# Self-attention of a fused decoder: where the early values' products stand in TensorE's order

### What is the reference?

```python
H, HK, HD, DM = 64, 8, 64, 128
q = (x @ Wq.T + bq).reshape(B, S, H, HD).transpose(0, 2, 1, 3)
k = (x @ Wk.T + bk).reshape(B, S, HK, HD).transpose(0, 2, 1, 3)
v = (x @ Wv.T + bv).reshape(B, S, HK, HD).transpose(0, 2, 1, 3)
...
scores = jnp.einsum('bhqd,bhkd->bhqk', q, k) * scale
scores = jnp.where(allowed[None, None], scores, neg)           
logits = jnp.concatenate([scores, sink], axis=-1)
probs = jax.nn.softmax(logits, axis=-1)[..., :-1]
o = jnp.einsum('bhqk,bhkd->bhqd', probs, v)
...
return o @ Wo.T + bo
```

### What does the change do?

In TensorE's program, step `u` calls `weigh_early(u - 3)` ahead of `score(u)` instead of behind it. The waits inside both functions are as they were. No other engine's program is changed.

```diff
                 for u in range(N + STEPS):
                     what = other_work(u)
+                    if 0 <= u - V_LAG < N:
+                        weigh_early(u - V_LAG)
                     if u < N:
                         score(u)
                     if u == T_LAG:
                         wait_freed(pe, ("v", 0, 0))
-                    if 0 <= u - V_LAG < N:
-                        weigh_early(u - V_LAG)
                     if 0 <= u - T_LAG < N:
                         transpose_probs(u - T_LAG)
```

### Where does the old version spend its time?

How to read it: one execution, slowest core, us unless ns; L and a number is a source line. 1 busy time by engine, 2 the same in 40 slices (tenths; PEclk the granted TensorE clock), 3 DMA queues, 4 the chain that set the end, 5 groups by cost and what they waited for, 6 DMA issues and landing times. The chain is left out here.

```text
span 1568.2 us, 60518 instructions; the slowest of 8 cores (1559.6 to 1568.2 us)
## 1 busy us (share of the span) xinstructions
PE 1405.3 (90%) x23156; PEld 1124.0 (72%) x23156; DVE 1047.7 (67%) x2980; ACT 1086.9 (69%) x5238; POOL 1042.3 (66%) x1538
## 2 busy tenths in 40 slices
PE   5789999999999999999999999999297595988593
PEld 4678888888888878888888888887275464878362
DVE  4677777777787777777777777876353363334555
ACT  3788888888888888888888888888064362323453
POOL 1568889888898888888988888889422142332130
PEclk7999999999999999999999999999687677999685
DMA  7000000000000000000000000001111800000100
GB/s 197 6 10 6 14 11 10 13 9 13 11 10 10 11 13 8 13 10 12 13 6 15 10 12 10 6 9 33 35 32 44 236 9 0 1 1 2 27 1 7
DMA packets 34766, 35.28 MB, mean 22 GB/s; under 512 B 6832, under 2 KB 29360, under 8 KB 33968
## 3 DMA queue, kind: packets, MB, share of 16 engines
q1 hardware_dynamic: 34480, 31.41, 7.5%
HBM read 26.94 MB, written 0.26 MB: 17 GB/s over the span
## 5 line engine op out<-in xcount | busy, mean ns | idle before, releaser
L561 ACT ACTIVATE room<-a_s,a_shift 128x129 f32<-128x129 f32 (+1 forms) x2048 | 679.4, 363 | 181.7 <-DVE a_shift L671 173.3
L516 POOL TENSOR_TENSOR room<-room,a_rden 128x516 f32<-128x516 f32 (+1 forms) x512 | 416.6, 835 | 144.7 <-DVE a_rden L677 142.4
L561 ACT ACTIVATION_READ_ACCUMULATOR room<-a_s,a_shift 128x1 f32 x2048 | 465.5, 227 | 0.0
L670 DVE TENSOR_REDUCE a_shift<-a_s 128x2 f32<-128x258 f32 x512 | 215.5, 421 | 141.9 <-PE a_s L851 137.8
L851 PE MATMUL a_s<-a_keys_queries 64*64 64x128 f32 (+1 forms) x8192 | 224.3, 249 | 0.0
L644 DVE TENSOR_TENSOR a_keys_queries<-a_work,a_bq 128x512 f32<-128x512 f32 x254 | 175.5, 691 | 57.3 <-PE a_work L787 54.3
L526 POOL TENSOR_TENSOR a_oT_l<-room,a_oT_h 128x256 fp32r<-128x256 f32 x256 | 186.9, 730 | 20.6
L851 PEld LDWEIGHTS a_s<-a_keys_queries 64*64 64x64 f32 x8192 | 195.7, 135 | 0.0
L787 PE MATMUL a_work<-a_xT_h,a_wq_h 128*128 128x256 f32 x508 | 163.8, 322 | 9.7 <-issue 9.7
L894 PE MATMUL a_po<-room,a_v 128*64 128x256 f32 x1024 | 167.0, 404 | 0.0
L684 DVE COPY room<-a_pt 128x512 f32<-128x512 f32 (+1 forms) x257 | 163.7, 637 | 2.1 <-PE a_pt L884 2.0
(11 more groups left out here) (501 smaller groups left out, 3097.7 us busy)
## 6 DMA issues: line engine op xcount, KB each, us to landing
a_early_v<-a_v SPq DMA_DIRECT2D x64, 64.0 KB, 2.1
a_xT_raw<-x_turned SPq DMA_DIRECT2D x16, 128.0 KB, 2.3
a_x<-x SPq DMA_DIRECT2D x16, 128.0 KB, 2.4
w_f_w<-L_ffn_w1T SPq DMA_DIRECT2D x1, 2048.0 KB, 9.2
w_f_w<-L_ffn_w3T SPq DMA_DIRECT2D x1, 2048.0 KB, 16.2
w_g_keys<-L_attn_keys SPq DMA_DIRECT2D x1, 2048.0 KB, 10.1
nx_all<-L_attn_WqT SPq DMA_DIRECT2D x1, 1536.0 KB, 10.6
room<-L_xattn_a_li_w SPq DMA_DIRECT2D x5, 256.0 KB, 5.5
```

What stands on the lines that cost most here:

```text
L516: ins = pool.tensor_tensor(tiles, tiles, rden[:, u % 2, seg:seg + 4].rearrange("p (h a) -> p h a", a=1).broadcast_to([128, 4, width]), ALU ...
L561: ins = act.activation(probs[:, u % P_RING, to:to + width], s[:, first:first + width], ACT.Exp, bias=shift[:, par, seg:seg + 1], accum_out ...
L670: dve.tensor_reduce(shift[:, par, at:at + 2], score_tiles(u, r, LATE_SINK, L_W), X_AXIS, ALU.max, negate=True)
```

### How fast was the old version?

| | before |
|---|---|
| the profiled execution's own time | 1570.02 us |
| its span (slowest core) | 1568.2 us |
| TensorE matmuls busy | 1405.3 us, 90% of the span |
| ScalarE busy | 1086.9 us, 69% |
| VectorE busy | 1047.7 us, 67% |
| GpSimd busy | 1042.3 us, 66% |
| TensorE busy from 300 to 500 us, granted clock | 199.80 of 200 us, 1.00 |
| mask matmuls (L837), first and last start | 21.1 and 1085.4 us |

### What did the forecast say?

TensorE, without free time in attention, was to wait in a ring of about 4.55 us. Nine plain steps gaining 0.64 us and three 0.5 make 7.3 us a block, 117 us over 16 blocks: 1680 us, range 1645 to 1702.

### What happened to the run time?

Run time went up by 6.2%.

The change made the kernel slower: 1668.99 us median of 6 runs (1661.2 to 1704.75), against 1574.01 us (1564.42 to 1700.57) for the kernel before in the same comparison. The ratio is 1.0618, with a 95% interval of 1.0552 to 1.0683; times the 1564.6 us of before this is 1661 us, 97 us more.

The account below looks back on a forecast made before the run.

Parts of the forecast that it names:

- The mechanism that it named: Self-attention steps: TensorE, without free time, waits ahead of the scores for ScalarE's copy, and the wait feeds back; 117 us.
- two terms of the sum: Attention stage: a ring of about 4.55 us, and twelve of 16 steps lengthened in each of 16 blocks; 117 us.
- That the wait feeds back: Attention steps: scores, shift, exponentials, copy, early products and next scores become one ring of about 4.55 us.
- Without feedback: Attention steps: a stall of 0.25 us in twelve steps of a block, about 1610 us; no chance of its own.
- That steps with a key or value projection stay: Four of a block's 16 attention steps, at 4.61 us, already exceed the ring and do not grow.
- The first term that was too large: Attention steps: ring of 4.10 us from mask to copy's end, 0.37 early products, 0.08 to 0.1 signal; about 4.55 us.
- From the copy's end to the early products' weight load: Signal from ScalarE's copy to TensorE in the ring, estimated at 0.08 to 0.1 us from usual gaps.
- The second: Each of 16 blocks: nine plain steps gain 0.64 us, three of about 4.04 to 4.08 gain 0.5; 7.3 us.
- The step with the own tokens: Counted among a block's three attention steps of about 4.04 to 4.08 us, each to gain 0.5 us.

### Why was the prediction right?

The prediction was 1680 us, in a range of 1645 to 1702, and slower by over 2% with a chance of 0.93. The kernel takes 6.18% longer, 1661 us against 1564.6 us. The mechanism that it named was right. Of the added time, 117 us were forecast and 97 came, because two terms of the sum were too large.

**The main cause** is a ring that the new order closes. TensorE works in program order. The early products read the transposed probabilities that ScalarE copied in the step before, and the scores of the next step now stand behind them: scores, shifts, first exponentials, ScalarE's copy, early products, next scores. That ring is 4.45 to 4.46 us long, while TensorE's own work of a plain step takes 3.90 us. TensorE now idles for 91.6 us ahead of the early products, where it was 1.2 us, and the attention stage went from 1064 to 1158 us. With the new order kept, but the early products reading a constant tile and waiting for no copy, the stage took 1076 us: 82 of the 94 us hang on the dependency. The Trainium skill, in "Perfetto Trace Analysis", section Optimization Strategy, advises to find the gaps on the engine that limits and the semaphore behind each; the trace agrees, with 76.3 of the 91.6 us ended by the copy.

**That the wait feeds back** was the step on which the size depended. Without feedback a copy that ends 0.19 us after the next mask's old start would cost about 0.25 us a step, and the kernel would have come to 1610 us. It fed back: plain steps grew by 0.55 us. Moving ScalarE's rounding behind its copy, in the changed kernel, shortened the step from 4.45 to 4.18 us and the stage by 46 us; the same move in the kernel before changed nothing (ratio 1.0011). A step set by TensorE's own work would not react at all, and one that a stall lengthened once, without feedback, would not have grown by more than the copy was late, 0.19 us and the signal.

**That steps with a key or value projection stay** was nearly right: they have 4.6 us of TensorE work, longer than the ring, and grew by only 0.06 us, to 4.67.

**The first term that was too large** is the ring's length, forecast at 4.55 us and measured at 4.45 to 4.46. The early products were put at 0.37 us, by the distance from their weight load to that of the transposes behind them. In front of the mask they take 0.27 us, from 707.78 to the mask's start at 708.05, or 0.16 us from weight load to weight load. The 0.37 us held an idle 0.17 us of the weight loads, between the early products and the transposes. When the early products left that place, most of the stretch stayed: from the scores' first weight load it was 0.67 us to that of the early products, and is now 0.86 us to that of the transposes, of which 0.07 us is idle (708.95 to 709.02). The Trainium skill, in "TensorEngine Tiling (Array Packing)", section Key Properties, says that changing the tiling mode drains TensorE. By that rule a gap goes with the switch from 64x64 to 64x128 tiles, and the trace agrees: the weight loads idle ahead of the transposes in both orders, 0.17 us behind the early products and 0.07 us behind the scores, and not at all between the early products and the mask, where the tiles stay 64x64. From the copy's end to the early products' weight load, put at 0.08 to 0.1 us, it was 0.12 us (707.66 to 707.78).

**The second** is the count of steps. The step with the own tokens was taken as one of about 4.08 us; it has 4.35 us of work and grew by 0.07 instead of 0.5 us. And the first block was counted like the others, though its steps last about 5 us anyway: TensorE was busy for only 61.7 of its first 79 us before the change, while ScalarE and VectorE also prepare the weights. It grew by 0.8 us instead of 7.3 on the two cores compared (by 2.3 us by the medians of the eight cores of each execution). The last block, which has no projections for a next one, grew by 8.5 us. The blocks add up: 0.8 us, fourteen at 6.05 and 8.5 us are 94 us, the length by which the stage grew.

**What stays open** is the 12 us that remain with the new order and without the wait, 0.04 us in a plain step. With the early products reading the constant tile it is 1.22 us from the first 64x64 weight load to that of the transposes, and 1.18 before the change, which is nearly all of the 0.04; but that run's early products also write other banks and read another tile, so the order's share of it is not shown.

### What carries over to other kernels?

In an engine that works in program order, an operation put ahead of another makes that one wait for whatever the first waits for. Before moving work forward, follow its operand back to its producer, and from there through the producer's own program to see whether it starts from the work that is now behind. If it does, the step is the longer of the engine's own work and the length of that ring, and a copy that ended only 0.2 us late cost 0.55 us a step here. The ring's length, read off the trace of the kernel before, came out 0.1 us too long here, because one link was taken from a place where it had other neighbours than it would have. Count, too, in how many steps the ring is longer than the engine's own work: here it was eleven of the sixteen steps of a block, and few of the first block's.

### What did the runs show of the hardware that was not expected?

- The weight loads idle ahead of the transposes in both orders, but not for the same time: 0.17 us behind the early products and 0.07 us behind the scores. Moving the early products away still left the stretch between the scores' first weight load and the next group's 0.19 us longer (0.86 against 0.67 us), so little was gained there.
- TensorE's waits of about half a microsecond in every plain step, 93% busy instead of 99.9%, did not touch its clock: from 100 to 900 us it was granted 1.00, the higher of the two levels (2.4 GHz), as before.
- The scores' 32 weight loads took 0.76 to 0.79 us behind the sinks' products. In the run with the early products between the mask and the scores they took 0.84 us in the steps where those products had waited for the copy, and 0.81 us where they had not.
